# Attention stage: normalised rows split into float16 halves on ScalarE and GpSimd and transposed by DMA, instead of transposed on TensorE and split out of PSUM

**Trace summary.** How to read it: one execution, slowest core, us unless ns; L and a number is a source line. 1 busy time by engine, 2 the same in 40 slices (tenths; PEclk the granted TensorE clock), 3 DMA queues, 4 the chain that set the end, 5 groups by cost and what they waited for, 6 DMA issues and landing times.

```text
span 2434.8 us, 44815 instructions
## 1 busy us (share of the span) xinstructions
PE 2066.7 (85%) x15994; PEld 1486.1 (61%) x15994; DVE 1432.7 (59%) x3680; ACT 1400.5 (58%) x2648; POOL 1241.2 (51%) x1527
## 2 busy tenths in 40 slices
PE   4721699999999999499999999412999999999997
PEld 4610366666666666377777777301666666676665
DVE  6888644444444432288889888687445444444431
ACT  6910466666666665267777777302666666666663
POOL 6601566676666664343344344103666667666663
PEclk8555799999999999799999999755999999999998
DMA  8890243343343322222332232201234334333322
GB/s 282 271 328 1 81 89 60 66 90 64 64 87 70 61 47 35 52 95 83 100 103 94 87 103 86 81 0 46 71 70 89 59 66 89 64 65 87 53 45 27
DMA packets 169413, 207.74 MB, mean 85 GB/s; under 512 B 20528, under 2 KB 156720, under 8 KB 169008
## 3 DMA queue, kind: packets, MB, share of 16 engines
q1 hardware_dynamic: 111920, 138.47, 17.5%
q0 software_dynamic: 57344, 67.29, 16.8%
HBM read 120.76 MB, written 101.71 MB: 91 GB/s over the span
## 4 chain that ended last, share of the span: by engine, by line
PE 78%; DVE 11%; ACT 3%; issue 3%; POOL 2%; DMA 2%; POOLq 0%; SPq 0%; ACTq 0%; DVEq 0%
PE ps L1090 23%; PE ps L1092 23%; PE ps L1091 23%; DVE junk L839 4%; PE ps L1111 4%; PE ps L1196 1%; ACT zz L585 1%; PE ps L1252 1%; DVE nmax L1042 1%; DMA z_d<-zz 1%; PE ps L1157 1%; PE ps L1209 1%; POOL xe L494 1%; DVE bst L766 1%; DVE seen L923 0%
## 5 line engine op out<-in xcount | busy, mean ns | idle before, releaser
L951 DVE SCALAR_TENSOR_TENSOR hid_l<-hf,hid_h 128x512 f16<-128x512 f32 x512 | 355.0, 694 | 664.2 <-ACT hid_h L559 663.0
L1092 PE MATMUL ps<-w_h,hid_l 128*128 128x256 f16 x2048 | 558.2, 273 | 0.0
L1091 PE MATMUL ps<-w_l,hid_h 128*128 128x256 f16 x2048 | 558.2, 273 | 0.0
L1090 PE MATMUL ps<-w_h,hid_h 128*128 128x256 f16 x2048 | 558.2, 273 | 0.0
L634 ACT ACTIVATE hf<-ps,b 128x512 f32<-128x512 f32 x512 | 350.9, 685 | 164.9 <-PE ps L1092 157.4
L1090 PE MATMUL ps<-xt_h,w_h 128*128 128x512 f16 x1024 | 390.2, 381 | 2.8 <-DVE xt_l L947 2.8
L1091 PE MATMUL ps<-xt_l,w_h 128*128 128x512 f16 x1024 | 390.0, 381 | 0.0
L1092 PE MATMUL ps<-xt_h,w_l 128*128 128x512 f16 x1024 | 389.9, 381 | 0.0
L559 ACT ACTIVATE hid_h<-hf 128x512 f16<-128x512 f32 x512 | 322.3, 630 | 16.4
L559 ACT ACTIVATE ys<-ps,weight 128x256 f32<-128x256 f32 x256 | 121.4, 474 | 363.8 <-PE ps L1092 363.8
L494 POOL DMA_INDIRECT xe<-z_d,tok x256 | 264.0, 1031 | 100.3 <-issue 77.4
(11 more groups left out here) (227 smaller groups left out, 4119.9 us busy)
## 6 DMA issues: line engine op xcount, KB each, us to landing
w_st<-fc_t SPq DMA_DIRECT2D x32, 1024.0 KB, 5.7
xin<-x SPq DMA_DIRECT2D x32, 512.0 KB, 5.4
z_d<-zz SPq DMA_DIRECT2D x32, 512.0 KB, 4.0
xin<-x_d SPq DMA_DIRECT2D x32, 512.0 KB, 5.3
out<-x SPq DMA_DIRECT2D x32, 512.0 KB, 3.0
z_d<-z SPq DMA_DIRECT2D x32, 512.0 KB, 4.5
xe<-z_d,tok POOLq DMA_INDIRECT x256
weight<-gate_d,gate_at POOLq DMA_INDIRECT x256, 2.3
```

The lines of the kernel that those rows point to most:

```text
L951: dve.scalar_tensor_tensor(hid_l[:, n % 2, f, :], hf[:, f % HF, :], HS, hid_h[:, n % 2, f, :], ALU.mult, ALU.subtract).then_inc(s_hl, 1)
L1090: pe.matmul(dst, lh, rh, start=first, stop=False)
L1091: pe.matmul(dst, lh, rl, start=False, stop=False)
L1092: return pe.matmul(dst, ll, rh, start=False, stop=last)
```

**Timings so far.**

| what | value |
|---|---|
| median of 3 runs | 2436.63 us (2436.27 to 2437.42) |
| profiled execution | 2436.48 us, span 2434.8 us |
| busy over the whole span | PE 85%, DVE 59%, ACT 58%, POOL 51% |
| 1260 to 1360 us (inside attention) | PE 96.93, DVE 89.04, ACT 71.93, POOL 40.43 us of 100; granted clock 1.00 |
| chain that ended last | PE 78%, DVE 11%, ACT 3%, issue 3%, POOL 2%, DMA 2% |
| ACT copy, 128x512 float32 to float16 (L559, `hid_h<-hf`) | mean 630 ns |

**Computes.**

```python
# x: (32, 512, 256) float32
def ffn(x):                                   # before its experts: a norm and a router
    xn = x_flat * rsqrt(mean(x_flat * x_flat) + EPS) * norm_weight
    logits = xn @ router_w.T + router_b
    ...
def attn(x):
    q, k, v = x @ W_q.T, x @ W_k.T, x @ W_v.T
    scores = q @ k.T / sqrt(D)                # causal mask, softmax over 512 keys
    return (softmax(scores) @ v) @ W_o.T
x = x + 0.5 * ffn(layernorm(x))
x = x + attn(layernorm(x))
x = x + 0.5 * ffn(layernorm(x))
```

**Modification.** Each normalised group is now split before it is transposed. ScalarE copies `zz` to float16 (`zr[..., 0, :]`), GpSimd subtracts that from `zz` to give the low half (`zr[..., 1, :]`), and SyncE issues four DMA transposes of 128x512 float16 each, which write both halves transposed (`zc`). The second norm does the same with `z2r` and `z2c`. The 16 TensorE transposes of a turn, the four evictions of high halves on ScalarE and the four of low halves on VectorE are gone. The store of `z2` follows its transposes one turn earlier than before, and SyncE's turns are written out instead of looped.

```diff
+        zr = sb("zr", [P, TG, 2, D], F16, att)
+        zc = sb("zc", [P, 2, 2, KD, S], F16, att)
+        z2r = sb("z2r", [P, TG, 2, D], F16, att)
+        z2c = sb("z2c", [P, 2, KD, S], F16, att)
...
 # SyncE
+            def columns(dst, src, done):
+                for t in range(TG):
+                    sp.dma_start_transpose(dst[:, :, :, t * P:(t + 1) * P].rearrange("p h k s -> p (h k) s"),
+                                           src[:, t].rearrange("p h d -> p (h d)")).then_inc(done, 16)
             def att_turn(c, u):
+                f, r = c - 1, c - 3
                 if on(c):
                     wait(sp, s_x2, TG * (c - RING + 1))
                     sp.dma_start(xin[:, u], group(x1_d, c)).then_inc(s_in[u], 16)
+                if on(f):
+                    sp.wait_ge(s_zrl, f + 1)
+                    wait(sp, s_s, TG * (f - 1))
+                    columns(zc[:, (u - 1) % 2], zr, s_zc)
                 if on(c - 3):
                     v = (u - 3) % 2
                     sp.wait_ge(s_x2, TG * (c - 2))
                     sp.dma_start(group(outf, c - 3), x2[:, v]).then_inc(s_x2st[v], 16)
-                if on(c - 4):
-                    sp.wait_ge(s_z2, c - 3)
-                    sp.dma_start(group(z_d, c - 4), z2[:, u % 2]).then_inc(s_zst[u % 2], 16)
-            turns(sp, att_turn)
+                if on(r):
+                    sp.wait_ge(s_z2l, r + 1)
+                    wait(sp, s_lg, r + NG)
+                    columns(z2c, z2r, s_z2c)
+                    sp.dma_start(group(z_d, r), z2[:, (u - 3) % 2]).then_inc(s_zst[(u - 3) % 2], 16)
+            for c in range(NG + RING):
+                att_turn(c, c % RING)
...
 # GpSimd
+                a, f, r = c - 2, c - 1, c - 3
+                if on(f):
+                    pool.wait_ge(s_zrh, f + 1)
+                    pool.tensor_tensor(zr[:, :, 1, :], zz[:, (u - 1) % 2], zr[:, :, 0, :], ALU.subtract).then_inc(s_zrl, 1)
                 if on(c):
                     ...
                     row_factors(0, 1).then_inc(s_scale, 1)
+                if on(r):
+                    pool.wait_ge(s_z2h, r + 1)
+                    pool.tensor_tensor(z2r[:, :, 1, :], z2[:, (u - 3) % 2], z2r[:, :, 0, :], ALU.subtract).then_inc(s_z2l, 1)
...
 # ScalarE
-                if on(f):
-                    wait(act, s_s, TG * (f - 1))
-                    hi_halves(s_tp, f + NG, flat(zt_h[:, (u - 1) % 2]), s_th)
...
                     normalise(z2[:, v], x2[:, v], 1).then_inc(s_z2, 1)
+                    act.wait_ge(s_z2, r + 1)
+                    wait(act, s_z2c, 16 * TG * r)
+                    copy(z2r[:, :, 0, :], z2[:, v]).then_inc(s_z2h, 1)
...
-                if on(r):
-                    hi_halves(s_z2t, r, flat(z2t_h[:, :, :]), s_z2h, 0)
...
                     normalise(zz[:, u % 2], xin[:, u], 0).then_inc(s_z, 1)
+                    act.wait_ge(s_z, c + (NG + 1))
+                    wait(act, s_zc, 16 * TG * c)
+                    copy(zr[:, :, 0, :], zz[:, u % 2]).then_inc(s_zrh, 1)
...
 # VectorE
-                if on(f):
-                    lo_halves(s_th, f + NG, flat(zt_l[:, (u - 1) % 2]), flat(zt_h[:, (u - 1) % 2]), s_tl)
...
-                if on(r):
-                    lo_halves(s_z2h, r, flat(z2t_l[:, :, :]), flat(z2t_h[:, :, :]), s_z2l, 0)
...
 # TensorE
-                    pe.wait_ge(s_z2l, KD * r)
-                    logit_products(7, z2t_h[:, :, :], z2t_l[:, :, :]).then_inc(s_lg, 1)
+                    pe.wait_ge(s_z2c, 16 * TG * r)
+                    pe.wait_ge(s_lge, r + (NG - 1))
+                    logit_products(7, z2c[:, 0], z2c[:, 1]).then_inc(s_lg, 1)
                 if on(a):
                     pt(a, 0)
-                if on(f):
-                    ...
-                    pe.wait_ge(s_z, f + (NG + 1))
-                    transposes(ps[2], zz[:, zf], s_tp, rear_read)
...
                 if on(f):
-                    pe.wait_ge(s_tl, KD * (f + (NG + 1)))
+                    pe.wait_ge(s_zc, 16 * TG * (f + 1))
                     for m in range(KD):
+                        wait(pe, s_vl, KD * (f - 1) + (m + 1))
                         for k in range(KD):
                             last = split3(ps[2][:, m, :], (g_h[:, k, m * P:(m + 1) * P], g_l[:, k, m * P:(m + 1) * P]),
-                                          (zt_h[:, zf, k, :], zt_l[:, zf, k, :]), k == 0, k == KD - 1)
+                                          (zc[:, zf, 0, k, :], zc[:, zf, 1, k, :]), k == 0, k == KD - 1)
                         last.then_inc(s_u, 1)
-                if on(r):
-                    ...
-                    pe.wait_ge(s_z2, r + 1)
-                    transposes(ps[0], z2[:, (u - 3) % 2], s_z2t, front_read)
```

More of the change, by code:

```diff
@@ L241, in macaron @@
         z2 = sb("z2", [P, 2, TG, D], F32, att)
-        z2t_h = sb("z2t_h", [P, KD, S], F16, att)
-        z2t_l = sb("z2t_l", [P, KD, S], F16, att)
+        zr = sb("zr", [P, TG, 2, D], F16, att)
+        zc = sb("zc", [P, 2, 2, KD, S], F16, att)
+        z2r = sb("z2r", [P, TG, 2, D], F16, att)
+        z2c = sb("z2c", [P, 2, KD, S], F16, att)
         nmax = sb("nmax", [P, TG], F32, att)
@@ L298, in macaron @@
         s_v, s_vh, s_vl = sem("s_v"), sem("s_vh"), sem("s_vl")
-        s_z2t, s_z2h, s_z2l = sem("s_z2t"), sem("s_z2h"), sem("s_z2l")
+        s_zrh, s_zrl, s_zc = sem("s_zrh"), sem("s_zrl"), sem("s_zc")
+        s_z2h, s_z2l, s_z2c = sem("s_z2h"), sem("s_z2l"), sem("s_z2c")
         s_aux, s_trp = sem("s_aux"), sem("s_trp")
@@ L540, in att_turn @@
                     row_factors(0, 1).then_inc(s_scale, 1)
-                a = c - 2
+                if on(r):
+                    pool.wait_ge(s_z2h, r + 1)
+                    pool.tensor_tensor(z2r[:, :, 1, :], z2[:, (u - 3) % 2], z2r[:, :, 0, :], ALU.subtract).then_inc(s_z2l, 1)
                 if on(a):
@@ L720, in att_turn @@
                     act.wait_ge(s_scale2, r + 1)
-                    act.wait_ge(s_lg, r + (NG - 1))
                     wait(act, s_zst[v], 16 * (NG // 2) + 8 * (r - v))
                     normalise(z2[:, v], x2[:, v], 1).then_inc(s_z2, 1)
+                    act.wait_ge(s_z2, r + 1)
+                    wait(act, s_z2c, 16 * TG * r)
+                    copy(z2r[:, :, 0, :], z2[:, v]).then_inc(s_z2h, 1)
                 if on(f):
                     hi_halves(s_u, f, flat(u_h[:, :, :]), s_uh)
-                if on(r):
-                    hi_halves(s_z2t, r, flat(z2t_h[:, :, :]), s_z2h, 0)
                 if on(f):
@@ L731, in att_turn @@
                     act.wait_ge(s_scale, c + (NG // 2 + 1))
-                    wait(act, s_tp, KD * (c + (NG - 1)))
+                    wait(act, s_zrl, c - 1)
                     normalise(zz[:, u % 2], xin[:, u], 0).then_inc(s_z, 1)
+                    act.wait_ge(s_z, c + (NG + 1))
+                    wait(act, s_zc, 16 * TG * c)
+                    copy(zr[:, :, 0, :], zz[:, u % 2]).then_inc(s_zrh, 1)
             turns(act, att_turn)
@@ L1236, in scores @@
                 wait(pe, s_x2, TG * (a - 1) + q + 1)
-                if q < KD:
-                    wait(pe, s_z2l, KD * (a - 2) + (q + 1))
                 dst = bank(q)[:, 0:P * (q + 1)]
@@ L1242, in scores @@
                     split3(dst, (u_h[:, k, cols], u_l[:, k, cols]),
-                           (zt_h[:, v, k, 0:P * (q + 1)], zt_l[:, v, k, 0:P * (q + 1)]), k == 0, False)
+                           (zc[:, v, 0, k, 0:P * (q + 1)], zc[:, v, 1, k, 0:P * (q + 1)]), k == 0, False)
                 pe.matmul(bank(q)[:, P * q:P * (q + 1)], ident_b[:, :], causal[:, :], start=False, stop=True).then_inc(s_s, 1)
@@ L1272, in att_turn @@
                     wait(pe, s_ptl, TG * (a - 1) + TG if on(a - 1) else TG * NG)
-                    pe.wait_ge(s_z2l, KD * r)
-                    logit_products(7, z2t_h[:, :, :], z2t_l[:, :, :]).then_inc(s_lg, 1)
+                    pe.wait_ge(s_z2c, 16 * TG * r)
+                    pe.wait_ge(s_lge, r + (NG - 1))
+                    logit_products(7, z2c[:, 0], z2c[:, 1]).then_inc(s_lg, 1)
                 if on(a):
                     pt(a, 0)
-                if on(f):
-                    def rear_read(k):
-                        wait(pe, s_vl, KD * (f - 1) + (k + 1))
-                    pe.wait_ge(s_z, f + (NG + 1))
-                    transposes(ps[2], zz[:, zf], s_tp, rear_read)
                 if on(a):
@@ L1288, in att_turn @@
                 if on(f):
-                    pe.wait_ge(s_tl, KD * (f + (NG + 1)))
+                    pe.wait_ge(s_zc, 16 * TG * (f + 1))
                     for m in range(KD):
+                        wait(pe, s_vl, KD * (f - 1) + (m + 1))
                         for k in range(KD):
                             last = split3(ps[2][:, m, :], (g_h[:, k, m * P:(m + 1) * P], g_l[:, k, m * P:(m + 1) * P]),
-                                          (zt_h[:, zf, k, :], zt_l[:, zf, k, :]), k == 0, k == KD - 1)
```

(8 more changed lines are left out.)

**Predicted.** TensorE was taken to bound the attention, with a loop of little slack: 4.8 us a turn from the longer chain plus 1 us for the clock, 5.8 x 32 = 185 us, gave about 2620 us, range 2490 to 2860 us.

**Outcome.** New time over old: 1.0816, so slower.

| | before | after |
|---|---|---|
| median | 2437.24 us (8 runs) | 2636.29 us (2634.02 to 2637.65, 8 runs) |
| ratio after / before | | 1.0816, 95% interval 1.0804 to 1.0827 |
| profiled span | 2434.8 us | 2635.3 us |
| attention, mean time from one normalisation of `zz` to the next (30 turns) | 16.34 us | 22.41 us |

The kernel became 8.2% slower. All of it lies in the attention: 6.07 us a turn in 30 turns are 182 us, the first turn is 7.0 us longer, and from the last `zz` to the first load of the next stage it is 11.3 us more, together 200 us.

The account below looks back on a forecast made before the run.

Parts of the forecast that it names:

- the turn it worked out: Attention, one normalisation of `zz` to the next: 21.1 us, 4.8 us more than the 16.33 us before.
- 1 us for the clock: Attention turn: TensorE waits some 5 us, is less busy and gets a lower granted clock; 1 us added a turn.
- The way to a faster kernel that it named: Attention: transposes land in about 2 us, GpSimd takes 2.4 us; turn 16.0 us, about 2426 us; chance of faster 0.06.
- The stretch in series: From the start of `zz`'s normalisation to the products with `g`: 13.0 us instead of 7.1.
- The copy: Within that stretch, the float16 copy of 1024 columns: about 1.1 us.
- the four transposes: Within that stretch, four DMA transposes of 128 KB: estimated 6.5 us, with 3.0 us for a plain store as floor.
- GpSimd's subtraction: Within that stretch, the subtraction giving the low half: between 2.4 and 4.3 us, taken as 3.0.
- The rest of the loop: From the products with `g` to the next normalisation: 9.25 us less 1.09 us of transposes, 8.2 us.
- The transposes taken off TensorE alone: Attention: two sets of eight, 1.04 and 1.09 us, alone worth about 2.1 us a turn, 68 us in 32 turns.
- The second norm had nearly a turn for its transposes: Attention: the second norm's DMA transposes have nearly a whole turn to land; no size given.
- VectorE's relief: Attention: four low halves fewer on VectorE, claimed to lie off the loop; no size given.

**Why the prediction was right, and which terms were off.**

**The main cause.** The change took TensorE's transposes off and put a longer chain in series into the loop that sets the turn. `zz` can be normalised only when `v` is evicted, and the products with `g` of the same turn need its halves. From the normalisation to those products it took 7.08 us through TensorE and 11.89 us through copy, subtraction and DMA transposes, and TensorE waited 169 us in all for the transposed halves. What shows it is the kernel in which the second norm was back on TensorE: it took 2676.8 us, and 2471.3 us when its products read the halves of the group before, with all the same work done (on the wrong group's rows) and only the latency out of the loop. So 205.5 of the 238 us which that kernel had lost were latency and what follows from it, the lower clock among it.

**The forecast** was 2620 us (2490 to 2860) and slower; measured were 2636.3 us. It named the mechanism, and the turn it worked out, 21.1 us and 1 us for the clock, stands against 22.41 us. The way to a faster kernel that it named, transposes landing in about 2 us, did not come: they took 6.4 us. Its steps:

- *The stretch in series would be 13.0 us.* It was 11.9 us. The copy took 1.06 us (1.1 foreseen), the four transposes 6.4 us from first issue to use (6.5 foreseen, an estimate that no row bore), and GpSimd's subtraction 2.13 us, not 3.0. That term was taken between two rows of 128x1024, 4316 and 2362 ns; it lay below both.
- *The rest of the loop, from the products with `g` to the next normalisation, would be 8.2 us, and the clock 1 us more.* This was too small: it was 9.7 and 10.8 us in two turns, so the clock cost about 1.5 and 2.6 us. The twelve products with `g` alone took 1.5 and 2.5 us more than at the full clock. After a wait of 4.2 us the granted clock was 0.53 for the next 3.3 us, and a product with `g` took 592 ns on average. With matmuls put into the wait the clock in the attention rose from 0.87 to 0.96 and the kernel took 2582.1 us, 54 us less. The short estimate here and the long one above nearly cancelled (1.1 us too much, on average 1.4 us too little); that the total was closer than its parts is luck.
- *The transposes taken off TensorE alone were worth 2.1 us a turn.* For the first norm that was wrong. Its 1.04 us of transposes stood in a gap in which TensorE waits for the softmax anyway. With the latency out of the loop and the first norm's transposes off TensorE, most turns took 16.91 us, not 16.34 less 1.04: the wait for `pt_l`, the low halves of the softmax's result, grew from 0.44 to 1.18 us, since the new copy (1.06 us) stands ahead of the exponentials on ScalarE, where only 0.47 us had been free.
- *The second norm had nearly a turn for its transposes.* That held only because the turn had become 22.4 us long. With the first norm put back on TensorE and only the second by DMA, the kernel took 2614.4 us in one run, 175 us more than the kernel before beside it, and the router logits waited up to 5.5 us a turn for `z2c`. Here too the chain ran in series, and GpSimd's row factors (the scale and shift of each row) for the other norm stood ahead of the subtraction.
- *VectorE's relief was off this loop.* VectorE was busy 356.25 us of the 400 between 1100 and 1500 us before and 224.56 us after. Most of that fall comes of the longer turns: in one turn it is 14.6 against 12.6 us. No run tested what these 2 us are worth alone.

**Why the two losses do not add.** The second norm alone cost 175 us, both 199 us, the first alone 238 us. Each norm closes a loop of its own around TensorE's turn, and the longer one sets the time: 22.2 us a turn with the second alone, 22.4 us with both, where TensorE waited for the second norm's transposes only once, after the last normalisation of `zz`. The first alone cost more than both, 23.85 us a turn, because the second norm's transposes on TensorE then stand behind the wait, partly at the low clock: 1.37 us instead of 1.09.

**The issue, not the transfer.** Four transposes of 128 KB took 5.12 us on SyncE to issue, 1.27 us each, and the last landed 2.52 us after its issue began: 512 KB in 6.4 us, against 3.1 us for a plain store of 512 KB, which goes to device memory and not to SBUF. The Trainium skill, Advanced Engine Details and Errata, section X-Bar Transpose (TRN2), says that transposing DMAs on this chip are as fast as regular ones. The trace does not agree for this form: four small ones issued in series took about twice as long as the store. The Trainium skill, DMA: Bandwidth & Descriptors, section Issuing engines are not separate DMA queues, says that the time to initiate a DMA is usually small beside the DMA. Here it is not: the issue, 1.27 us, is half of the 2.5 us to landing, and the issues of the first three are 3.9 of the 6.4 us.

**What could not be told apart.** Whether fewer, larger transposes would issue faster was not tried, nor a schedule that splits both norms a whole turn ahead without changing what is computed.

**What to carry to other kernels.**

Before work is moved off a busy engine, follow the moved data from its source to its use: if both lie in the same turn, the length in series counts and not the load of the engines, and a saving on the bounding engine is worth only what doesn't stand in a gap. Starting transfers early and waiting late is what the Trainium skill advises (DMA: Bandwidth & Descriptors, section Rules for kernel authors). These runs agree: the same transposes cost 205.5 us less when they had a turn to land, in a kernel that gave up the right result for it. Put one part of a change back at a time, since two loops of about the same length hide each other.

**What the runs showed of the hardware.**

- A DMA transpose of 128x512 float16 took SyncE 1.27 us to issue, a plain transfer of 512 KB in the same stage 0.58 us (`out<-x`); the transpose landed 2.5 us after its issue in the median.
- GpSimd's subtraction of 128x1024 (float32 less float16, to float16) took 2.13 us beside a busy VectorE, less than either float32 row of that size before (2362 and 4316 ns).
- After TensorE had been nearly idle for 4.2 us, the granted clock was 0.53 over the next 3.3 us. Matmuls without use, put into that wait, raised it from 0.87 to 0.96 between 1100 and 1500 us and made the kernel 54 us faster.
- With the first norm's latency out of the loop, a few turns ran part of their products at the lower clock behind a wait of 1.17 us, 0.42 us for 256 columns and not 0.27; most turns with the same wait kept the full clock.
